# Attention's first rows ahead of the second group's combining: a change in the order of work on one Trainium2 core

## The chip, the cores and the metric

The kernel runs on one core of one Trainium2 chip, as one launch. The metric is device time in microseconds (us), the median of several runs. A core has five engines with an instruction stream of their own each: TensorE (PE) multiplies matrices and transposes, VectorE (DVE) and ScalarE (ACT) work on elements, GpSimd (POOL) does some elementwise work and indirect transfers, SyncE (SP) issues transfers. They meet only at semaphores. PEld in the profile is TensorE's loading of weights.

## The reference, cut to what matters

Four layers with residuals: a linear attention, a mixture of experts, a causal softmax attention, and the mixture again. The change lies where the first mixture ends and the causal attention begins.

```
x = x + attn_a(layernorm(x))          # x: 2 x 2048 x 256
x = x + ffn(layernorm(x))             # mixture: top 2 of 8 experts, beside a dense branch, mixed by a gate
x = x + attn_b(layernorm(x))          # this one
x = x + ffn(layernorm(x))

def attn_b(x):
    Q, K, V = x @ Wq.T + bq, x @ Wk.T + bk, x @ Wv.T + bv
    scores = Q @ K.T / 16             # within each batch, causal
    return softmax(scores) @ V @ Wo.T + bo

def ffn(x):                           # its end
    gate = sigmoid(concat(abel_out, moe_out) @ gc_w + gc_b)
    return x + abel_out * (1 - gate) + moe_out * gate
```

## The kernel before

The 4096 tokens (2 batches of 2048) lie in 32 tiles of 128 partitions by 256 channels, in the tensor xs. Four tiles are a group, so there are 8 groups, 4 to a batch. A row n of attention is one tile of 128 queries, 0 to 31; row n needs the keys and values of its batch's groups up to its own, and its own group's queries.

The attention stage first ends the mixture, group by group: the gate (`gate_in`, then an exponential on ScalarE in `open_gate`, then `gate_out`), the combining (`gather`, in two halves of six DVE instructions each: the dense part and two experts' results are added to xs), the layer norm's statistics on DVE (`statistics`), its roots on GpSimd, and `normalise` on DVE, which writes the normalised tiles.

From these come the group's **keys** (PE transposes the normalised tiles in two halves, `key_part`; the score matrix Q K' is folded into one weight, so the transposed tiles themselves serve as keys), its **values** (`value_part`, two halves) and its **queries** (`query_part`, two halves). Matrices are held as a high part and a low part so that three matmuls give the precision of one in full float32: for each half ScalarE copies the high part from PSUM (`high_keys`, `high_values`, `high_queries`), and then DVE subtracts to get the low one (`low_keys`, ...). The halves of keys, values and queries share the PSUM banks 7 and 3, so each has to be copied out before the next is written.

A row goes through: `scores` on PE, `highest` (row maximum, DVE), `exponential` (ACT), `turn` (PE transposes the probabilities, in chunks of up to four blocks), `high_shares` and `low_shares` (ACT and DVE copy the turned ones in two parts), `weigh` (PE, times the values), `finish` (DVE, divides and adds to xs). The engines' programs are written out by hand in this order and each engine takes its instructions strictly in order. The loop over n runs from 0 to 32; in its turn n each engine first takes row n - 1's turning and shares, then row n's scores, maximum and exponential, then row n - 1's weighing and finish. Into these turns the next group's work is hung: `ahead(n)` says which group g is being prepared in turn n and by which quarter q of it. Before the change every group of a batch but its first has its keys made in turn q = 1, its values in q = 2 and its queries in q = 3.

On DVE, group 0 and all of group 1's combining and statistics come before the loop; in turns 0 to 3 follow group 1's normalising and group 2's gate, combining and statistics. A query half of a group g of 1 or more waits on PE until both halves of its group's values are split (SWITCH is the second batch's first group):

```
                    if g == SWITCH:
                        pe.wait_ge(exp_ok, BT * g // GB)
                    elif g >= 1:
                        pe.wait_ge(v_ok, 2 * (g + 1))
```

The lines that the rows below name: L2068 combining, L705 to L716 statistics, L723 roots (POOL), L2077 and L2081 normalising, L2037 to L2043 the gate's first part, L2048 to L2053 its second, L2113 row maximum, L2242 exponential, L2359 turning, L2106 low shares, L2118 and L2121 finish, L2312 key transposes, L2301 every three-part matmul (scores, queries, values, weighing), L202 ScalarE's copies, L2220 its copy of queries, L2097 the low part of the values.

Of the kernel before, what the change touches and what calls it, by code (L numbers as in the profile page):

```python
# [29 lines left out]
def build(nc, d, out):  # L30
# [24 lines left out]
    with ctx:  # L55
# [1873 lines left out]
        def attention(after_it):  # L1929
# [73 lines left out]


            def ahead(n):
                g, q = n // GT + 1, n % GT
                return (g, q) if g % GB else (None, None)

            def switching(n):
                return n // BT if n % BT == 0 and n >= 1 and n < NR else 0  # L2010
# [16 lines left out]
            def vector(v):  # L2027
# [111 lines left out]
                    low_queries(0, j)  # L2139
                for h in range(2):  # L2140
                    low_values(0, h)
                gather(1, 0)
                gather(1, 1)
                statistics(1)
                for n in range(NR + 1):
                    g, q = ahead(n)
                    if n >= 1:
                        low_shares(n - 1, slice(0, 2))
                    if EARLY_FROM < n <= EARLY_FROM + EARLY:
                        after_it.early.choose(v, n - EARLY_FROM - 1)  # L2150
                    if switching(n):
                        for j in range(KC):
                            low_queries(SWITCH, j)
                        low_shares(n - 1, slice(2, None))
                        finish(n - 1)
                        highest(n)
                        for h in range(2):
                            low_values(SWITCH, h)
                    elif n < NR:
                        if g and q == 1:  # L2160
                            low_keys(g, 0)
                        if g and q == 2:
                            low_values(g, 0)
                        highest(n)
                        if g and q == 1:
                            low_keys(g, 1)
                        if g and q == 2:
                            low_values(g, 1)
                        if g and q == 3:
                            for j in range(KC):  # L2170
                                low_queries(g, j)
                        if n == BT - 1:
                            low_keys(SWITCH, 0)
                        if n >= 1:
                            low_shares(n - 1, slice(2, None))
                            if n == NR - 1:

                                v.wait_ge(pT_ps, at[n - 1, (n - 1) % BT // GT] + 1)
                                after_it.early.first_rows(v)
                            if n > EARLY_FROM:  # L2180
                                after_it.early.locate(v, n - EARLY_FROM - 1)
                            finish(n - 1)
                        if n == BT - 1:
                            low_keys(SWITCH, 1)
                    else:
                        low_shares(n - 1, slice(2, None))
                        finish(n - 1)
                    if EARLY_FROM - 1 <= n < EARLY_FROM + EARLY - 1:
                        after_it.early.rows_of(v, n - EARLY_FROM + 1)

                    now = n // GT
                    if n < NR and n % GT == 0 and now + 1 < NG:
                        normalise(now + 1)
                    if n < NR and now + 2 < NG:
                        if n % GT == 0:
                            gate_in(now + 2)
                        if n % GT == 1:
                            gate_out(now + 2)
                            gather(now + 2, 0)
                        if n % GT == 2:  # L2200
                            gather(now + 2, 1)
                        if n % GT == 3:
                            statistics(now + 2)
                    if NR - 8 <= n < NR - 1:

                        v.wait_ge(x3_ok, GT * (n - NR + 9))
                        after_it.statistics(v, n - NR + 8)

            def scalar(act):
# [47 lines left out]
                for n in range(NR + 1):  # L2257
                    g, q = ahead(n)
                    early = n - EARLY_FROM if EARLY_FROM <= n < EARLY_FROM + EARLY else None
                    if n >= 1:  # L2260
                        high_shares(n - 1, slice(0, 2))
                    if early is not None:
                        after_it.early.raise_(act, early, 0)
                    if n < NR and n % GT == 1 and n // GT + 2 < NG:
                        open_gate(n // GT + 2)
                    if switching(n):
                        for j in range(KC):
                            high_queries(SWITCH, j)
                        high_shares(n - 1, slice(2, None))
                        exponential(n)  # L2270
                        for h in range(2):
                            high_values(SWITCH, h)
                    elif n < NR:
                        if g and q == 1:
                            high_keys(g, 0)
                            high_keys(g, 1)
                        if g and q == 2:
                            high_values(g, 0)
                            high_values(g, 1)
                        if g and q == 3:  # L2280
                            for j in range(KC):
                                high_queries(g, j)
                        if n == BT - 1:
                            high_keys(SWITCH, 0)
                        if n >= 1:
                            high_shares(n - 1, slice(2, None))
                        exponential(n)
                        if n == BT - 1:
                            high_keys(SWITCH, 1)
                        if early is not None:  # L2290
                            after_it.early.raise_(act, early, 1)
                            after_it.early.residual(act, early)
                            after_it.early.logits(act, early)
                    else:
                        high_shares(n - 1, slice(2, None))

            def tensor(pe):
# [92 lines left out]
                for n in range(NR + 1):  # L2390
                    g, q = ahead(n)
                    early = n - EARLY_FROM if EARLY_FROM <= n < EARLY_FROM + EARLY else None
                    if n >= 1:
                        pe.wait_ge(exp_ok, n)
                        for c in range(min(2, (n - 1) % BT // GT + 1)):
                            turn(n - 1, c)
                        if n == NR:
                            after_it.early.turn_rows(pe, 0)
                    if early is not None:
                        after_it.early.turn(pe, early, 0)  # L2400
                    if switching(n):
                        for j in range(KC):
                            query_part(SWITCH, j)
                        weigh_row(n - 1)
                        scores(n)
                        for h in range(2):
                            value_part(SWITCH, h)
                    elif n < NR:
                        if g and q == 1:
                            key_part(g, 0)  # L2410
                        if g and q == 2:
                            value_part(g, 0)
                        scores(n)
                        if g and q == 1:
                            key_part(g, 1)
                        if g and q == 2:
                            value_part(g, 1)
                        if g and q == 3:
                            for j in range(KC):
                                query_part(g, j)  # L2420
                        if n == BT - 1:
                            key_part(SWITCH, 0)
                        if EARLY_FROM < n <= EARLY_FROM + EARLY:
                            after_it.early.rank(pe, n - EARLY_FROM - 1)
                        if n >= 1:
                            weigh_row(n - 1)
                        if early is not None:
                            after_it.early.turn(pe, early, 1)
                            after_it.early.route(pe, early)
                        if n == BT - 1:  # L2430
                            key_part(SWITCH, 1)
                    else:
                        weigh_row(n - 1)
# [69 lines left out]
```

## Time and profile before

| | |
|---|---|
| median of 3 runs | 1322.04 us (1310.57, 1322.04, 1322.39) |
| the profiled execution | 1321.78 us, its span 1320.0 us |
| PE, DVE busy in the span | 88%, 65% |
| mean granted clock of TensorE | 0.931 of full speed |
| attention begins (first gate on DVE) | 581.2 us from the span's start |

Times in the rows are microseconds from the span's start. A releaser ("<-") is the instruction whose end let the waiting one go on. The granted clock is 1.00 at 2.4 GHz and 0.50 at 1.2 GHz; a mean between them is a stretch with both.

### The profile page before, as it was taken

To read this page: it belongs to the slowest core of one execution; us is meant where nothing else is said; L and a number is where in the kernel's file an instruction comes from. 1 tells how busy PE (TensorE), PEld (TensorE's weight loads), DVE (VectorE), ACT (ScalarE), POOL (GpSimd) and SP (SyncE) were. 2 spreads that over 40 slices of the span, in tenths; PEclk is the share of its full clock that TensorE was granted. 3 is DMA by queue.
4 is the path that set the end of the run, shared out by engine and by line. 5 is a ranking of instruction groups with operands and counts; after the bars stand their busy time and mean duration, and the time that the engine had idled before them with its cause. 6 is when DMAs were issued, how large, how long until landed. Compare 5 with 4: busy or idle time off the path is not lost.

```text
span 1320.0 us, 25866 instructions
## 1 busy us (share of the span) xinstructions
PE 1166.6 (88%) x7208; PEld 1012.9 (77%) x7209; DVE 861.9 (65%) x2758; ACT 494.8 (37%) x961; POOL 415.0 (31%) x494
## 2 busy tenths in 40 slices
PE   7988968888999999945999989999994999999958
PEld 6746657776888899934789878888873889899947
DVE  6668767756666666655876667766672766666646
ACT  1104624244444444422333333343542444444435
POOL 3003116872444444410000000105573444444410
PEclk8998968779999999976999999998896999999979
DMA  9401314445444533360011100001247534433357
GB/s 295 140 8 65 128 64 156 160 161 181 133 140 138 162 96 88 93 224 0 1 49 49 49 20 30 1 1 65 97 165 240 188 120 124 120 105 111 105 189 256
DMA packets 72271, 149.15 MB, mean 113 GB/s; under 512 B 10918, under 2 KB 36210, under 8 KB 72186
## 3 DMA queue, kind: packets, MB, share of 16 engines
q1 hardware_dynamic: 51626, 92.87, 20.3%
q0 software_dynamic: 19776, 54.45, 13.7%
q8 instruction: 42, 0.69, 0.2%
q10 hardware_dynamic: 784, 0.79, 0.2%
q14 instruction: 43, 0.35, 0.1%
HBM read 82.63 MB, written 65.44 MB: 112 GB/s over the span
## 4 chain that ended last, share of the span: by engine, by line
PE 52%; issue 11%; DVE 7%; POOL 7%; DMA 5%; ACT 2%; POOLq 1%; SPq 1%; DVEq 0%; ACTq 0%
PE bank L2301 18%; PE bank L1842 6%; PE bank L1843 6%; PE bank L1844 6%; POOL slots_in L1474 4%; PE bank L1868 3%; PE bank L1706 3%; PE bank L1921 3%; DMA xh<-slots_in 2%; PE bank L2359 2%; POOL xh L1484 2%; PE bank L1851 2%; POOLq L1483 1%; POOL results L1495 1%; PE bank L2312 1%
## 5 line engine op out<-in xcount | busy, mean ns | idle before, releaser
L1842 PE MATMUL bank<-ew,rows 128*128 x852 | 298.2, 350 | 5.8 <-DVE rows L1357 3.8
L1843 PE MATMUL bank<-low_in,rows 128*128 x852 | 273.6, 321 | 0.0
L1844 PE MATMUL bank<-ew,rows 128*128 x852 | 272.2, 319 | 0.0
L1495 POOL DMA_INDIRECT results<-xh x142 | 143.2, 1009 | 293.7 <-DVE xh L1385 275.5
L1842 PEld LDWEIGHTS bank<-ew,rows 128*128 128x128 f32 x852 | 161.4, 189 | 17.0 <-issue 9.7
L1844 PEld LDWEIGHTS bank<-ew,rows 128*128 128x128 f32 x852 | 161.0, 189 | 11.4
L1673 ACT ACTIVATE xh<-bank 128x512 f32<-128x512 f32 x142 | 85.1, 599 | 219.3 <-PE bank L1844 219.3
L1843 PEld LDWEIGHTS bank<-low_in,rows 128*128 128x128 f32 x852 | 162.0, 190 | 6.2
L1394 DVE TENSOR_TENSOR rows<-bank,rows 128x512 fp32r<-128x512 f32 x142 | 98.2, 692 | 93.2 <-ACT rows L202 93.2
L1474 POOL DMA_INDIRECT slots_in<-xh,work x120 | 118.1, 984 | 78.3 <-DVE work L1236 44.7
L723 POOL TENSOR_TENSOR work<-work,mhalf 128x8 f32<-128x8 f32 x24 | 39.6, 1649 | 323.7 <-DVE work L716 311.0
L202 ACT ACTIVATE rows<-bank 128x512 fp32r<-128x512 f32 x142 | 85.1, 599 | 77.2 <-PE bank L1868 77.2
L2301 PE MATMUL bank<-values,shares 128*128 128x256 f32 x816 | 111.5, 288 | 1.9 <-DVE shares L2106 1.9
L2301 PE MATMUL bank<-keys,queries 128*128 128x512 f32 (+2 forms) x480 | 107.7, 377 | 0.0
L1706 PE MATMUL bank<-abw,work 128*128 128x8 f32 (+1 forms) x512 | 102.5, 348 | 3.9 <-ACT work L207 2.1
L2301 PEld LDWEIGHTS bank<-values,shares 128*128 128x128 f32 x816 | 101.7, 190 | 4.4 <-DVE shares L2106 3.6
L1706 PEld LDWEIGHTS bank<-abw,work 128*128 128x128 f32 x512 | 88.2, 216 | 13.8 <-ACT work L207 2.8
L2301 PEld LDWEIGHTS bank<-keys,queries 128*128 128x128 f32 x480 | 85.9, 195 | 13.6
L1378 DVE TENSOR_TENSOR xh<-bank,work 128x256 f32<-128x256 f32 x142 | 60.3, 425 | 49.8 <-issue 46.7
L1357 DVE SCALAR_TENSOR_TENSOR rows<-bank,rows 128x256 fp32r<-128x256 f32 x142 | 60.3, 424 | 41.4 <-ACT rows L207 38.0
L1484 POOL DMA_DIRECT2D xh<-slots_in x142 | 78.5, 553 | 27.8 <-issue 26.8
L1868 PE MATMUL bank<-ident,xh 128*128 128x128 f32 x568 | 85.6, 273 | 0.7 <-ACT xh L1673 0.7
(347 smaller groups left out, 2016.2 us busy)
## 6 DMA issues: line engine op xcount, KB each, us to landing
xh<-slots_in POOLq DMA_DIRECT2D x142, 129.0 KB, 2.6
low_in<-low SPq DMA_DIRECT2D x32, 512.0 KB, 5.0
xh<-results SPq DMA_DIRECT2D x14, 1032.0 KB, 5.4
dense<-ab SPq DMA_DIRECT2D x12, 512.0 KB, 7.2
xs<-in_L_attn_a_x_dram SPq DMA_DIRECT2D x4, 1024.0 KB, 8.4
ew<-in_L_ffn_ew_dram SPq DMA_DIRECT2D x2, 2048.0 KB, 13.3
ew<-in_L_ffn_ew_dram SPq DMA_DIRECT2D x4, 1024.0 KB, 14.4
low<-xh SPq DMA_DIRECT2D x8, 512.0 KB, 2.7
```

The lines of the kernel that those rows point to most:

```text
L202: return eng.activation(o, i, ACT.Copy, scale=scale)
L1394: v.tensor_tensor(f32r(q[:, 1]), bank[:, 4 + k % 2, :], q[:, 0], ALU.subtract).then_inc(hidT_ok, 1)
L1474: pool.indirect_dma_start(out=xg, out_offset=bass.IndirectOffsetOnAxis(ap=slot[:, k, t:t + 1], axis=0), in_=place[h][:, t - h * GT, :], in ...
L1484: pool.dma_start(xr[j % RING], xg[bass.ds(at, P), :]).then_inc(x_ld[j % RING], 16)
L1495: pool.indirect_dma_start(out=yg, out_offset=bass.IndirectOffsetOnAxis(ap=back[j % RING], axis=0), in_=yr[j % RING], in_offset=None).then_ ...
L1673: act.activation(hid[k % 2], bank[:, 2 + k % 2, :], ACT.Gelu).then_inc(hid_ok, 1)
L1706: last = pe.matmul(o, of[:, c, t * P:(t + 1) * P], abw[:, c, some], start=(c == 0), stop=(c == KC - 1))
L1842: pe.matmul(o, hi, f32r(high(c)), start=(c == 0), stop=False)
L1843: pe.matmul(o, hi, f32r(low(c)), start=False, stop=False)
L1844: last = pe.matmul(o, lo, f32r(high(c)), start=False, stop=(stop and c == chunks[-1]))
L1868: last = pe.transpose(bank[:, 4 + k % 2, c * P:(c + 1) * P], hid[k % 2][:, c * P:(c + 1) * P], ident[:])
L2301: last = pe.matmul(o, f32r(left(x)), f32r(right(y)), start=(start and q == 0), stop=(stop and q == 2), skip_group_check=True)
```

## The change

Group 1's first half of combining moves from ahead of the loop into turn 0, behind row 0's maximum; its second half, its statistics, group 2's first gate part and group 1's normalising go into turn 1, behind row 0's finish. Group 1's keys move from turn 1 to turn 2, its values from 2 to 3, and its queries stay in turn 3, now behind the values. Group 2's second gate part and first half of combining move to turn 2, the second half and the statistics to turn 3; ScalarE's exponential for that gate moves from turn 1 to turn 2. All later groups keep their order.

```diff
             def ahead(n):
                 g, q = n // GT + 1, n % GT
-                return (g, q) if g % GB else (None, None)
+                if n < GT:
+                    return g, {2: "k", 3: "vq"}.get(q, "")
+                return (g, {1: "k", 2: "v", 3: "q"}.get(q, "")) if g % GB else (None, "")
...
                 for h in range(2):
                     low_values(0, h)
-                gather(1, 0)
-                gather(1, 1)
-                statistics(1)
                 for n in range(NR + 1):
                     g, q = ahead(n)
...
-                        if g and q == 1:
+                        if "k" in q:
                             low_keys(g, 0)
-                        if g and q == 2:
+                        if "v" in q:
                             low_values(g, 0)
                         highest(n)
...
                     now = n // GT
-                    if n < NR and n % GT == 0 and now + 1 < NG:
+                    if n == 0:
+                        gather(1, 0)
+                    elif n == 1:
+                        gather(1, 1)
+                        statistics(1)
+                        gate_in(2)
+                        normalise(1)
+                    elif n == 2:
+                        gate_out(2)
+                        gather(2, 0)
+                    elif n == 3:
+                        gather(2, 1)
+                        statistics(2)
+                    elif n < NR and n % GT == 0 and now + 1 < NG:
                         normalise(now + 1)
-                    if n < NR and now + 2 < NG:
+                    if GT <= n < NR and now + 2 < NG:
...
-                    if n < NR and n % GT == 1 and n // GT + 2 < NG:
+                    if n < NR and n % GT == (1 if n >= GT else 2) and n // GT + 2 < NG:
                         open_gate(n // GT + 2)
...
                         scores(n)
-                        if g and q == 1:
+                        if "k" in q:
                             key_part(g, 1)
-                        if g and q == 2:
+                        if "v" in q:
                             value_part(g, 1)
-                        if g and q == 3:
+                        if "q" in q:
                             for j in range(KC):
                                 query_part(g, j)
```

The same three conditions change in the programs of ScalarE, and ahead of `highest` and `scores` as behind them.

## Rows read from the trace of the kernel before

**Rows 1.** The page, busy time of each engine (share of the span, instructions).

```profile
PE 1166.6 (88%) x7208; PEld 1012.9 (77%) x7209; DVE 861.9 (65%) x2758; ACT 494.8 (37%) x961; POOL 415.0 (31%) x494
```

**Rows 2.** By stretch: us; busy PE, PEld, DVE, ACT, POOL; granted clock; DMA, GB/s.

```profile
608.00:616.40 8.40, 0.00 (x0) 0.00 (x0) 7.75 (x25) 0.44 (x2) 0.59 (x1) 0.69 0.00 0
...
623.60:625.00 1.40, 1.36 (x7) 1.36 (x8) 1.30 (x7) 0.38 (x1) 0.00 (x0) 0.54 0.00 0
...
649.10:657.70 8.60, 8.60 (x66) 8.02 (x65) 6.73 (x17) 3.06 (x6) 0.00 (x0) 1.00 0.00 1
```

**Rows 3.** Timeline, 608 to 620: start, us, engine, line, operation [idle before <-releaser].

```profile
608.45 4.83 DVE L2068 SCALAR_TENSOR_TENSOR xs<-ab,work,xs 128x256 f32<-128x256 f32 x12
...
615.64 0.28 DVE L2113 TENSOR_REDUCE work<-bank 128x1 f32<-128x128 f32 x1
...
616.47 0.48 PE L2359 MATMUL bank<-ident,xh 128*128 128x128 f32 x1 [8.52 <-ACT xh L2242]
...
617.48 0.16 DVE L2077 SCALAR_TENSOR_TENSOR work<-work 128x4 f32<-128x4 f32 x1 [1.55 <-POOL work L723]
...
619.11 1.12 PE L2312 MATMUL bank<-ident,work 128*128 128x128 f32 x4 [2.17 <-DVE work L2081]
```

**Rows 4.** The chain that ended last, 619 to 624: start, us, what.

```profile
619.11 1.12 PE bank L2312 x4
620.23 1.28 PE bank L2301 x6
...
621.64 0.87 PE bank L2312 x4
...
623.64 0.69 PE bank L2359 x2
```

**Rows 5.** Timeline of DVE, 618 to 628.

```profile
618.97 0.16 DVE L2037 TENSOR_TENSOR work<-ew,work 128x8 f32<-128x8 f32 x1
...
619.70 0.28 DVE L2106 TENSOR_TENSOR shares<-bank,shares 128x128 fp32r<-128x128 f32 x1
...
621.68 0.42 DVE L2113 TENSOR_REDUCE work<-bank 128x1 f32<-128x256 f32 x1
...
623.77 0.15 DVE L2118 RECIPROCAL work<-work 128x1 f32<-128x1 f32 x1
...
624.36 0.16 DVE L2048 TENSOR_SCALAR work<-work 128x4 f32<-128x4 f32 x1
...
625.04 2.46 DVE L2068 SCALAR_TENSOR_TENSOR xs<-ew,work,xs 128x256 f32<-128x256 f32 x6
```

**Rows 6.** The chain that ended last, 627 to 636.

```profile
627.47 0.77 PE bank L2301 x6
...
629.73 0.68 ACT xh L2242 x2
630.45 0.55 PE bank L2359 x3
631.00 1.38 PE bank L2301 x6
...
632.45 2.84 PE bank L2301 x12
```

**Rows 7.** Timeline of all engines, 629 to 641.

```profile
629.23 0.60 ACT L202 ACTIVATE values<-bank 128x512 fp32r<-128x512 f32 x1 [2.28 <-PE bank L2337]
...
629.86 0.69 DVE L2097 TENSOR_TENSOR values<-bank,values 128x512 fp32r<-128x512 f32 x1 [0.96 <-ACT values L202]
...
635.31 0.69 ACT L2220 ACTIVATE queries<-bank,qbias 128x512 fp32r<-128x512 f32 x1 [0.69 <-PE bank L2301]
...
640.35 1.69 PE L2301 MATMUL bank<-values,shares 128*128 128x256 f32 x12 [0.81 <-DVE shares L2106]
```

**Rows 8.** PE alone by stretch, second batch: us, PE busy, granted clock, DMA.

```profile
772.00:775.00 3.00, 0.21 (x2) 1.00 0.00 0
775.00:778.00 3.00, 3.00 (x16) 0.51 0.00 0
```

More of the change, by code:

```diff
@@ L2273, in scalar @@
                     elif n < NR:
-                        if g and q == 1:
+                        if "k" in q:
                             high_keys(g, 0)
                             high_keys(g, 1)
-                        if g and q == 2:
+                        if "v" in q:
                             high_values(g, 0)
                             high_values(g, 1)
-                        if g and q == 3:
+                        if "q" in q:
                             for j in range(KC):
@@ L2408, in tensor @@
                     elif n < NR:
-                        if g and q == 1:
+                        if "k" in q:
                             key_part(g, 0)
-                        if g and q == 2:
+                        if "v" in q:
                             value_part(g, 0)
                         scores(n)
-                        if g and q == 1:
+                        if "k" in q:
                             key_part(g, 1)
-                        if g and q == 2:
+                        if "v" in q:
                             value_part(g, 1)
-                        if g and q == 3:
+                        if "q" in q:
                             for j in range(KC):
```

## The prediction

> **What bounds the kernel now.** I read the page's busy times first, then the stretches around the change, then the chain that ended last, and last the instructions of that stretch in order of time. The page says that TensorE (PE) is busy for 88% of the span and VectorE (DVE) for 65% [rows 1]; as an average over stages this does not say which of them the first attention rows wait for. The stretches do [rows 2]: from 608.0 to 616.4 us PE does nothing while DVE is busy 7.75 of 8.40 us, and from 649.1 on PE is busy without a gap. So the start of attention is a DVE stage, and from row 5 or so it is a PE stage. The timeline shows what PE waits for [rows 3]: twelve combining instructions of group 1 from 608.45, its statistics, and only at 615.64 the row maximum of row 0, whose scores PE had done before the stretch began. The softmax follows (PE's turning of row 0 starts at 616.47, after 8.52 us of waiting), and group 1's key transposes at 619.11. The diff changes the order of exactly this stretch; the number of instructions on every engine stays the same. What counts is therefore when a late point of the stretch is reached, after which everything is as before. I take PE's weighing of row 3, at 640.35 [rows 7], and call it W. Behind it no event of attention is tied to an absolute time (the loads of groups 2 and 3 were issued long before, the next one waits for group 3's combining, GpSimd only takes the roots behind the statistics), and PE is soon full [rows 2], so a shift of W should be a shift of the end.
>
> **Row 0 first.** DVE is free at 608.45 [rows 3] in both kernels. The maximum of row 0 now goes there, and the time from it to PE's turning is 616.47 - 615.64 = 0.83, so row 0 is turned at 609.3 and not at 616.5. PE then does the scores of row 1 in the hole, until about 610.6. DVE goes from the maximum on to the first half of group 1's combining (2.40, below), row 0's low shares (0.28) and row 1's maximum (0.42), which ends at 611.7 [rows 5]; PE weighs row 0 from 611.4 to 611.8 and turns row 1 from about 612.3 to 612.9. All of that is work that PE did behind 619.11 before.
>
> **What it costs group 1.** The chain from 608.45 to the key transposes was 10.66 us: twelve combines, statistics, GpSimd's roots, normalising [rows 3]. The chain now also holds what row 0 and row 1 need of DVE: two maxima (0.28 and 0.42), row 0's low shares (0.28), and row 0's finish, 624.36 - 623.77 = 0.59 [rows 3, 5]. That is 1.57, less 0.08 each time two of them overlap at their ends as the rows show: 1.3 us. The gate of group 2, which also moves ahead of normalising, costs nothing: it takes 619.70 - 618.97 = 0.73 [rows 5] and lies in DVE's wait for GpSimd's roots, 1.55 us in the trace [rows 3]; were that wait gone it would cost the 0.73. GpSimd has nothing else here. ScalarE's opening of that gate moves to row 2, ahead of the key copies; its input is ready 2 us before them, so nobody waits. So the key transposes start at 620.4 (bounds 619.9 to 621.0, from all four costs half hidden or not overlapped at all).
>
> **Rows 2 and 3 up to the queries.** PE has by then been idle again since 612.9, so I take its clock to be at the lower level, as it was behind the 8.4 us hole of before. At that level [rows 4] key half 0 takes 1.12; scores of row 1 took 621.64 - 620.23 = 1.41, of which 1.28 for six matmuls, and those of row 2, with 384 columns for 256, take 1.28 x 1.5 + 0.13 = 2.05; key half 1 takes 0.87 and its copy on ScalarE 0.60 [rows 7]: 625.06. Row 2's exponential takes 0.68 [rows 6]; its turning starts at 625.8. The clock came back at about 624.9 in the trace (a mean of 0.54 from 623.6 to 625.0 [rows 2] is 0.5 with full speed in the last 0.1 us), 5.8 us after 619.11; the same from 620.4 is 626.2, so I charge 0.2 for it. From there at full clock: turning 0.55, a half of the values 1.76 (627.47 to the copy at 629.23), scores of row 3 632.45 - 631.00 = 1.45, the second half of the values 1.76 [rows 6, 7]. That is 631.3, with the 0.2 631.5.
>
> **The new wait.** Queries of group 1 used to come one row behind the values and found them long copied. Now they come right behind them, and the PE program makes a query wait until both halves are split: copy 0.60 on ScalarE, subtraction 0.69 on DVE [rows 7], with the hand-overs 1.4 us in which PE stands, with the weighing of row 2 queued behind. The queries start at 632.9 and take 2.84 [rows 6]; the second query copy starts at 635.7, against 635.31 in the trace [rows 7]. So up to here the change has given nothing and lost 0.4 us: one row's work was done early (scores 1.41, turning 0.69, weighing half of 1.28, or 2.7 us at the low clock [rows 4]), and 1.3 at the keys, 0.64 for the wider scores and 1.4 at the queries took it back.
>
> **Row 3's tail on DVE.** From the second query copy to W the trace has 640.35 - 635.31 = 5.04: low queries, finish of row 2, statistics of group 2, low shares of row 3, and then the weighing. In the changed kernel the second half of group 2's combining comes between that finish and the statistics, because group 2's combining was pushed back by a row. It is six instructions, 2.46 busy [rows 5], or 2.40 from start to start with their ends overlapped. DVE is in order and has nothing left to wait for there, so the 2.40 lie on the path: the low shares of row 3 come that much later, and behind them W, row 4's maximum and everything else. W = 635.7 + 5.04 + 2.40 = 643.15, **2.8 us late**. The profiled execution took 1321.78 us at a span of 1320.0; with 2.8 it is 1324.6. It lies 0.26 below the median of the three runs, so I say 1324.6 for the median too.
>
> **Bounds of the unknown.** The clock between 620.4 and 631 is not in the trace. Were it full from the start, half of 1.12 + 2.05 + 0.87 and the 0.2 would go: W is 0.6 late. Were it low until the second half of the values began (five more us at half speed, of which some 2.5 are lost), W is 5 late. I take the trace's own return time. With the 0.5 either way of the keys, 0.1 to 5.5. Below nothing the sum doesn't reach, since even at full clock the 2.40 stay.
>
> **Rivals.** First, *the clock falls again before W*. PE has row 4's scores done at about 639.9 (640.35 less its 0.81 of waiting, plus the 0.4) and then waits some 3 us for the low shares, against 0.81 us before [rows 7]. The nearest row is in the second batch: PE was busy 0.21 of 3.00 us from 772 to 775, and the clock was 0.51 from 775 to 778 [rows 8]. If the same happens here, the weighing of row 3, the turning of row 4 and the key transposes behind it run at 1.2 GHz: the weighing's 1.69 again [rows 7] and some 0.2 for the turning, hence the shift grows to 4.7 and the time to 1326.5. Against it: PE works right up to that wait, and the clock of 608 held on for a while before it fell, as a mean of 0.69 between the levels 1.0 and 0.5 says.
>
> The Trainium skill's "TensorE: Matmul & The Clock Gate", section "HAM oscillation — how this bites in real kernels", says that waits between bursts of matmuls throttle the clock again, so that the next burst starts at half rate. By that rule the change opens one hole while it closes another; the rows at 775 agree, and whether this hole is long enough no row shows.
>
> Second, *the clock stays up in the first hole*, because PE now has work at 609.3 to 610.6, 611.4 to 611.8 and 612.3 to 612.9 where it had none. Then W is 0.6 late and the time 1322.4. Against it speaks that 612.9 to 620.4 is still 7.5 us without work, and a hole of 8.4 brought the clock down.
>
> Third, on the other side, *row 3's tail is covered*: if DVE gets through the second half of group 2's combining and the statistics while PE still does queries and row 2's weighing, the 2.40 and the 1.4 at the queries go, and what is left is the row done in the hole, 2.7 less 1.3: 1.4 less, 1320.4. It decides at one point, whether the statistics of group 2 end on DVE before ScalarE has copied row 3's shares, about 638. The program's order speaks against it: the combining stands behind row 2's finish, which needs the queries' PE work done.
>
> That the change does not do what it says I leave out: the order is the program's text, on in-order engines.
>
> **How the numbers follow.** The forecast has 0.42 (1324.6, own range 1322.4 to 1327), the clock falling before W 0.25 (1326.5), the clock staying up 0.13 (1322.4), the covered tail 0.1 (1320.4). The last 0.1 is for what does not belong to the change: the three runs lie between 1310.57 and 1322.39, 11.8 us apart, over four times my sum. A measurement of this kernel can tell about 1% (13 us) from no change, and none of the cases reaches it. The range runs from the lowest run plus the lower cases, 1312, to the highest run plus 5.5 and a little of the same spread, 1330. Faster by over 1% gets 0.03, slower 0.04, both from the spread alone; within 1% 0.93.
>
> **What would show it.** In the changed profile: row 0's maximum right behind 608.5 and its turning near 609.3; group 1's key transposes 1.0 to 1.8 us later, counted from the values' last subtraction; a PE wait of about 1.4 us between the second half of the values and the first query; PE waiting about 3 us for the low shares of row 3; statistics of group 2 directly behind six combines. The sum is wrong if the transposes are on time, if no PE wait stands at the queries, or if the shift of W does not reappear at the end of attention. The clock in 613 to 626 and 640 to 646 tells the first two rivals apart.

## The result, and the profile after

The changed kernel took 1325.74 us (median of 20 runs, 1317.64 to 1331.86), the kernel before 1320.31 in the same comparison (20 runs, 1310.57 to 1323.14). The ratio is 1.0043 with a 95% interval of 1.0023 to 1.0063, or some 3 to 8 us on 1320. The forecast was 2.8 us slower; the direction held, and the size measured is about twice that.

The profiled execution of the changed kernel is a quick one: 1317.87 us at a span of 1316.2, less than the profiled execution of before. The page's first part has the same work as in [rows 1], and no more:

```profile
PE 1159.5 (88%) x7208; PEld 1006.7 (76%) x7209; DVE 861.0 (65%) x2758; ACT 494.4 (38%) x961; POOL 414.4 (31%) x494
```

So the two spans can't be subtracted. Attention had begun earlier in this execution, by work the change does not touch: VectorE's last subtraction of group 0's values, the last thing both programs have in common, starts at 604.21, against 607.84 in the trace of before. I therefore count every time below from that instruction, and call it V. In the trace of before row 3 is weighed (W of the prediction) at V + 32.51, and the finish of row 15, the last of the first batch, starts at V + 160.04. In the changed one it is V + 35.99 and V + 165.61: **3.48 us late at W, 5.57 at row 15**.

From the timeline of the kernel before: V, the scores of row 5 and the finish of row 15.

```profile
607.84 0.69 DVE L2097 TENSOR_TENSOR values<-bank,values 128x512 fp32r<-128x512 f32 x1 [0.98 <-ACT values L202]
...
644.59 2.33 PE L2301 MATMUL bank<-keys,queries 128*128 128x512 f32 x12
...
767.88 0.48 DVE L2121 SCALAR_TENSOR_TENSOR xs<-bank,work,xs 128x256 f32<-128x256 f32 x1 [1.79 <-PE bank L2301]
```

The timeline of the changed kernel, all engines, from V on (start, us, engine, line, operation, idle before and releaser). The same operations of the kernel before stand here above and in [rows 3] and [rows 7], with line numbers 3 to 13 lower:

```profile
604.21 0.69 DVE L2100 TENSOR_TENSOR values<-bank,values 128x512 fp32r<-128x512 f32 x1 [0.98 <-ACT values L202]
604.82 0.28 DVE L2116 TENSOR_REDUCE work<-bank 128x1 f32<-128x128 f32 x1
605.01 2.46 DVE L2071 SCALAR_TENSOR_TENSOR xs<-ab,work,xs 128x256 f32<-128x256 f32 x6
...
605.65 0.33 PE L2372 MATMUL bank<-ident,xh 128*128 128x128 f32 x1 [1.32 <-ACT xh L2255]
...
608.84 0.48 DVE L2124 SCALAR_TENSOR_TENSOR xs<-bank,work,xs 128x256 f32<-128x256 f32 x1 [0.77 <-PE bank L2314]
609.24 2.46 DVE L2071 SCALAR_TENSOR_TENSOR xs<-ab,work,xs 128x256 f32<-128x256 f32 x6
...
617.54 1.12 PE L2325 MATMUL bank<-ident,work 128*128 128x128 f32 x4 [8.19 <-DVE work L2084]
...
629.63 0.70 PE L2314 MATMUL bank<-keys,whigh 128*128 128x512 f32 x2 [1.50 <-DVE values L2100]
...
634.65 2.45 DVE L2071 SCALAR_TENSOR_TENSOR xs<-ew,work,xs 128x256 f32<-128x256 f32 x6
...
637.14 1.40 DVE L705 BATCH_NORM_STATS2 work<-xs 128x6 f32<-128x256 f32 x4
...
640.20 1.68 PE L2314 MATMUL bank<-values,shares 128*128 128x256 f32 x12 [3.31 <-DVE shares L2109]
...
644.79 4.08 PE L2314 MATMUL bank<-keys,queries 128*128 128x512 f32 x12
...
769.82 0.48 DVE L2124 SCALAR_TENSOR_TENSOR xs<-bank,work,xs 128x256 f32<-128x256 f32 x1 [1.77 <-PE bank L2314]
```

Row 0 is indeed turned at once (V + 1.44, for V + 8.63 before). Then every new wait of the prediction is there: VectorE goes through two maxima, a subtraction and a finish between its combines, and group 1's key transposes come at V + 13.33 for V + 11.27; PE stands 1.50 us ahead of the first query; and it stands 3.31 us for row 3's shares, which lie on VectorE behind six combines and the statistics of group 2. The scores of row 5 are the surprise in size: twelve matmuls of the same shape as before take 4.08 us, and took 2.33 in the trace of before.

The granted clock shows why. By stretch, PE alone (us, busy time, clock, DMA), around W at 640.20:

```profile
640.20:641.20 1.00, 1.00 (x8) 1.00 0.00 0
641.20:642.00 0.80, 0.80 (x7) 0.86 0.00 0
642.00:648.00 6.00, 5.16 (x18) 0.50 0.01 3
648.00:650.00 2.00, 2.00 (x17) 0.85 0.00 0
```

PE ran at 2.4 GHz when it began to weigh row 3, and fell to 1.2 GHz within two microseconds, for more than six. That is the prediction's first rival, and it is the 2.1 us between 3.48 at W and 5.57 at row 15. The place is another than the rival's: it charged most of the loss to the weighing of row 3, which here still took 1.68 us, and 1.75 of it came with the scores of row 5.

### The profile page after: what moved, and what is told of

It reads as the page before. It is cut to its first block, busy times and chain, and to the rows that moved or that the text cites. A ratio compares the mean times of both kernels' runs of the same rounds, so it can differ in the third digit from the quotient of the medians.

```text
span 1316.2 us, 25866 instructions
## 1 busy us (share of the span) xinstructions
PE 1159.5 (88%) x7208; PEld 1006.7 (76%) x7209; DVE 861.0 (65%) x2758; ACT 494.4 (38%) x961; POOL 414.4 (31%) x494
## 4 chain that ended last, share of the span: by engine, by line
PE 51%; issue 11%; POOL 8%; DVE 7%; DMA 6%; ACT 2%; POOLq 1%; SPq 1%; DVEq 0%; ACTq 0%
PE bank L2314 18%; PE bank L1842 7%; PE bank L1843 6%; PE bank L1844 6%; POOL slots_in L1474 5%; PE bank L1868 3%; DMA xh<-slots_in 3%; PE bank L1921 3%; PE bank L2372 2%; PE bank L1706 2%; PE bank L1851 2%; POOL xh L1484 1%; POOLq L1483 1%; DVE xs L2071 1%; POOL work L723 1%
## 5 line engine op out<-in xcount | busy, mean ns | idle before, releaser
L1706 PE MATMUL bank<-abw,work 128*128 128x8 f32 (+1 forms) x512 | 95.2, 331 | 3.9 <-ACT work L207 2.1
L1706 PEld LDWEIGHTS bank<-abw,work 128*128 128x128 f32 x512 | 83.2, 205 | 12.1 <-ACT work L207 2.8
```

Source lines behind the costliest of these rows:

```text
L1706: last = pe.matmul(o, of[:, c, t * P:(t + 1) * P], abw[:, c, some], start=(c == 0), stop=(c == KC - 1))
```

## The experiments

All are counted from V as above. "Late" is against the trace of the kernel before. The ratios go by the runs of each group against the kernel before in the same group; with some ten runs of a kernel that lie up to 17 us apart they tell about 0.3%, so the traces carry the argument and the ratios say whether it agrees.

```
kernel         keys   first query   W     late at W   row 15   late   ratio, 95% interval
before         11.27  24.42        32.51     -        160.04     -    -
changed        13.33  25.42        35.99    3.48      165.61    5.57  1.0043 (1.0023 to 1.0063)
again          12.94  25.25        35.84    3.33      164.64    4.60  1.0040 (1.0010 to 1.0070)
qwait          12.93  23.53        34.47    1.96      164.03    3.99  1.0033 (1.0005 to 1.0060)
gather_early   12.92  25.08        33.16    0.65      160.64    0.60  1.0012 (0.9984 to 1.0041)
fill_late      12.93  25.09        35.67    3.16      163.24    3.20  1.0036 (1.0009 to 1.0062)
fill_first     13.16  23.54        34.16    1.65      162.66    2.62  1.0022 (0.9990 to 1.0054)
both           12.96  23.37        32.23   -0.28      159.70   -0.34  1.0005 (0.9977 to 1.0033)
row0_alone     11.48  23.93        32.03   -0.48      159.53   -0.51  0.9990 (0.9964 to 1.0017)
hidden_row     11.48  25.06        33.15    0.64      160.62    0.58  1.0001 (0.9971 to 1.0031)
before_fill    11.28  22.46        30.56   -1.95      158.04   -2.00  1.0015 (0.9984 to 1.0045)
hidden_fill    11.48  22.01        30.09   -2.42      157.53   -2.51  0.9992 (0.9961 to 1.0023)
both_fill      12.93  21.56        30.42   -2.09      157.86   -2.18  0.9983 (0.9952 to 1.0015)
```

**again** is the changed kernel once more.

> The changed kernel once more. Counted from the last subtraction of group 0's values on VectorE, the kernel before weighed row 3 after 32.51 us and finished row 15 after 160.04; the changed one after 35.99 and 165.61. Theory A (order): the first distance comes again within 0.5 us, since it is set by the order of VectorE's work, and the second is 3.5 us above the kernel before's if TensorE's clock holds at row 4, 5.6 if it falls. Rival B (clock): the first distance itself moves by a microsecond or more from one execution to the next. Time 1325.7, or 1.004 of the kernel before.

W came again at 35.84, within 0.15. The keys are 0.39 earlier than in the first trace, and a single row accounts for that: VectorE's wait in row 0's finish for PE's weighing was 0.77 us there, when the clock was already low at the weighing, and 0.38 here. The clock fell again, this time 0.2 us ahead of W, so that the weighing took 2.93 us and not 1.68:

```profile
646.60:647.00 0.40, 0.00 (x0) 0.90 0.00 0
647.00:647.80 0.80, 0.66 (x3) 0.50 0.00 0
```

```profile
647.14 2.93 PE L2314 MATMUL bank<-values,shares 128*128 128x256 f32 x12 [3.31 <-DVE shares L2109]
```

It came back sooner, so that 1.3 us were added up to row 15, where the first trace had 2.1. Theory A holds for W; what differs from one execution to the next is the low stretch around and behind it, and the lateness of 4.60 at row 15 lies between the two values that theory A named.

**qwait** takes the wait at the queries away. Half 0 of the queries lies in bank 7, which half 0 of the values used, half 1 in bank 3.

```diff
                     elif g >= 1:
-                        pe.wait_ge(v_ok, 2 * (g + 1))
+                        pe.wait_ge(v_ok, 2 * g + 1 + j)
```

> As the changed kernel, but a query half waits only for the value half that lies in its own bank. Theory A: the wait of 1.50 us ahead of the first query goes to under 0.1, the second query copy and the weighing of row 3 come 1.5 us earlier (34.5 us from the values' last subtraction). Rival: the wait was hidden, because VectorE's queue sets row 3's tail; then the weighing stays at 36.0. Time 1324 by A, 1325.7 by the rival.

The first query follows with no wait, and W is at 34.47: 1.4 earlier than in the repeated run, as theory A had it. The wait was on the path. PE still waits 3.29 us ahead of W, and the clock falls there.

**gather_early** moves one piece of VectorE's list.

```diff
+                        if n == 3:
+                            gather(2, 1)
                         if "q" in q:
                             for j in range(KC):
                                 low_queries(g, j)
...
                     elif n == 3:
-                        gather(2, 1)
                         statistics(2)
```

> As the changed kernel, but the second half of group 2's combining stands ahead of the low queries of row 3, where VectorE waited 2.53 us, and not behind row 2's finish. Theory A: nearly all of its 2.4 us leaves the path: the weighing of row 3 at 33.6 us from the values' last subtraction, TensorE's wait ahead of it at 0.9 and not 3.31 us, and with that the clock holds at row 4, so row 15 is finished at 161.2. Rival: the low queries come later by the same amount and nothing is won, 36.0. Time 1321.5 by A, 1325.7 by the rival.

VectorE in the changed kernel, between the values and the queries:

```profile
628.79 0.69 DVE L2100 TENSOR_TENSOR values<-bank,values 128x512 fp32r<-128x512 f32 x1 [0.63 <-ACT values L202]
632.01 0.75 DVE L2094 SCALAR_TENSOR_TENSOR queries<-bank,qbias,queries 128x512 fp32r<-128x512 f32 x1 [2.53 <-ACT queries L2233]
```

and in this one:

```profile
627.09 0.69 DVE L2100 TENSOR_TENSOR values<-bank,values 128x512 fp32r<-128x512 f32 x1 [0.62 <-ACT values L202]
627.70 2.46 DVE L2071 SCALAR_TENSOR_TENSOR xs<-ew,work,xs 128x256 f32<-128x256 f32 x6
630.31 0.75 DVE L2094 SCALAR_TENSOR_TENSOR queries<-bank,qbias,queries 128x512 fp32r<-128x512 f32 x1 [0.16 <-ACT queries L2234]
...
636.01 1.69 PE L2315 MATMUL bank<-values,shares 128*128 128x256 f32 x12 [0.80 <-DVE shares L2109]
```

Six combines that filled 2.46 us on the path now fill a wait of 2.53; the queries' subtraction still has 0.16 to wait, so they cost nothing. The last row is PE: its wait ahead of W is 0.80 and not 3.31. W is 2.7 earlier than in the repeated run (2.5 of it between the first query and W, where this move lies, and 0.2 ahead of the first query), and the clock holds at 1.00, so that nothing is added up to row 15. One moved call gives back most of the loss: 1.0012, not to be told from no change.

**fill_late** asks whether the wait ahead of W is what brings the clock down.

```diff
+                        if n == 4:
+                            for _ in range(26):
+                                pe.transpose(bank[:, 7, 0:P], ident[:], ident[:])
                         if n >= 1:
                             weigh_row(n - 1)
```

> As the changed kernel, with 26 transposes of the identity into the free PSUM bank 7 ahead of row 3's weighing, so that TensorE works for most of its 3.31 us wait there. It computes the same. Theory that the wait brings the clock down: the weighing of row 3 stays at 36.0 us from the values' last subtraction, the granted clock is 1.00 up to row 6, and row 15 is finished at 163.5 instead of 165.6. Rival, that the clock falls for what lay before it: 165.6 and a fall at row 4 as before. Time 1323.7 or 1325.7.

```profile
640.76 3.01 PE L2440 MATMUL bank<-ident 128*128 128x128 f32 x26
644.22 1.70 PE L2314 MATMUL bank<-values,shares 128*128 128x256 f32 x12 [0.46 <-DVE shares L2109]
```

```profile
644.20:654.00 9.80, 8.35 (x62) 1.00 0.01 2
```

W stays (35.67), the clock is 1.00 for the ten microseconds behind it, and the lateness at row 15 is that at W, 3.20 for 3.16. What was added behind W in the changed kernel, 2.1 us in the first trace and 1.3 in the second, was the wait's, by way of the clock. The ratio, 1.0036, is not apart from the changed kernel's.

**fill_first** fills the first hole of the changed kernel instead.

```diff
+                        if n == 2:
+                            for _ in range(64):
+                                pe.transpose(bank[:, 7, 0:P], ident[:], ident[:])
                         if "k" in q:
                             key_part(g, 0)
```

> As the changed kernel, with 64 transposes of the identity into the free PSUM bank 7 ahead of group 1's key transposes, so that TensorE works through most of the long first hole. It computes the same. If the clock is the only cost that the hole leaves, keys, scores and weighing behind it run at full speed: by half of 1.12 + 2.05 + 0.87 the weighing of row 3 comes 2.0 us earlier, 33.9 us from the values' last subtraction and not 35.8; the key transposes themselves stay at 12.9. Rival: VectorE's order sets these rows, and the weighing stays within 0.5 of 35.8. Time 1323.5 or 1325.

W at 34.16, 1.7 earlier; 2.0 was expected, and 0.2 of the difference is that the filling ended late and held the keys up (13.16). With the clock up through this stretch the changed order is still 1.65 late, and the wait ahead of W is 3.30 and brings the clock down as before. The 1.65 is against the kernel before with its own clock low; against that kernel with its waits filled (before_fill below, W at 30.56) the changed order is 3.60 late at W.

**both** puts the two mended places together.

> As the changed kernel, with a query half waiting only for the value half in its own bank and with the second half of group 2's combining ahead of row 3's low queries. Theory A: the combining now ends after the first query copy, so the two gains overlap; the low queries end 0.7 us earlier than with the combining moved alone, and row 3 is weighed at 32.4 us from the values' last subtraction, as in the kernel before (32.5). Rival that the gains add: 31.7. Time 1320, that of the kernel before.

W at 32.23: the gains overlap, as expected, and the changed order is then level with the kernel before. The row done in the hole pays for the later keys, and no more. With the clock up in both orders it comes out the same: 30.42 (both_fill below) for 30.56.

**row0_alone** is the kernel before with the first part of the change alone.

```diff
-                gather(1, 0)
-                gather(1, 1)
-                statistics(1)
                 for n in range(NR + 1):
...
                     now = n // GT
+                    if n == 0:
+                        gather(1, 0)
+                        gather(1, 1)
+                        statistics(1)
```

> The kernel before with one part of the change alone: row 0's maximum goes ahead of group 1's combining, all of group 1's keys, values and queries stay in turns 1, 2 and 3. Theory A: VectorE's chain to the key transposes grows by the maximum, 0.2 us (11.5 us from the values' last subtraction for 11.27), and row 3 is weighed at 32.7 for 32.51: no difference in time. Rival: row 0 ahead is the change's gain and the rest its loss, so that row 3 is weighed a microsecond earlier, 31.5. Time 1320.3 or 1319.3.

The keys are 0.21 late, as theory A said; W is 0.48 early, halfway to the rival. Neither number explains that alone. PE by stretch, from the maximum to W:

```profile
610.00:620.80 10.80, 0.33 (x1) 0.66 0.00 0
620.80:623.20 2.40, 2.35 (x12) 0.50 0.00 0
623.20:641.40 18.20, 15.67 (x101) 0.99 0.00 1
```

In this execution the clock came back some 2.8 us after the key transposes began at 620.85; in the trace of before it took 5.8 from the same point [rows 2, 4]. Half of those 3.0 us is more than the 0.7 that W gained against theory A, so the clock can account for it, and a single trace doesn't say whether row 0's place made it come back sooner. That stays open; in time there is no difference (0.9990).

**hidden_row** is another order for the same idea; its edit is shown against the changed kernel, without the line that takes the gate's exponential on ScalarE from its old place. Row 0's maximum goes first; in VectorE's wait for GpSimd come row 0's low shares, row 1's maximum and group 2's gate; PE does row 1's scores and row 0's weighing in the hole and the keys behind them, still in turn 1. Values and queries stay where they were.

```diff
-                    return g, {2: "k", 3: "vq"}.get(q, "")
+                    return g, {2: "v", 3: "q"}.get(q, "")
...
                         highest(n)
+                        if n == 1:
+                            gate_in(2)
+                            normalise(1)
+                            for c in range(KC):
+                                low_keys(1, c)
...
                         exponential(n)
+                        if n == 1:
+                            open_gate(2)
+                            for c in range(KC):
+                                high_keys(1, c)
...
                         if n >= 1:
                             weigh_row(n - 1)
+                        if n == 1:
+                            for c in range(KC):
+                                key_part(1, c)
...
                     if n == 0:
                         gather(1, 0)
+                        gather(1, 1)
+                        statistics(1)
                     elif n == 1:
-                        gather(1, 1)
-                        statistics(1)
-                        gate_in(2)
-                        normalise(1)
-                    elif n == 2:
                         gate_out(2)
                         gather(2, 0)
+                    elif n == 2:
+                        gather(2, 1)
                     elif n == 3:
-                        gather(2, 1)
                         statistics(2)
```

> Another order: row 0's maximum ahead of group 1's combining; row 0's low shares, row 1's maximum and group 2's gate lie in VectorE's wait for GpSimd's roots (1.55 us); TensorE does row 1's scores and row 0's weighing in the hole and the keys of group 1 behind them, still in turn 1; values in turn 2 and queries in turn 3 as in the kernel before. Theory A, that the shift is what VectorE's chain gains in work outside waits: key transposes at 11.6 us from the values' last subtraction, no wait at the queries, none at the tail, and the row done in the hole comes off: row 3 weighed at 31.2 for 32.51. Rival, that work in the hole gives nothing whatever the order: 32.5. Time 1319 or 1320.3.

The keys are 0.21 late for a whole row done ahead, as planned, and yet W is 0.64 late. PE by stretch:

```profile
608.90:619.70 10.80, 2.13 (x11) 0.61 0.00 0
619.70:628.20 8.50, 7.45 (x30) 0.50 0.01 2
628.20:641.40 13.20, 11.51 (x70) 0.99 0.00 0
```

The clock stayed at 1.2 GHz for 8.5 us after the key transposes, and values and scores went by at half speed. The expectation had reckoned with the clock of the trace of before, and missed by 2 us. It led to the last three runs, which hold the clock up in three orders and compare these at one clock.

**before_fill**, **hidden_fill** and **both_fill** are the kernel before, hidden_row and both with transposes of the identity in PE's waits ahead of group 1's keys, as in fill_first (70 + 16, 50 + 20 and 7 + 62 of them).

> The kernel before with TensorE kept working through its two waits at the start of attention: 70 transposes of the identity into the free PSUM bank 7 ahead of row 0's turning (a wait of 8.5 us) and 16 ahead of group 1's key transposes (2.2 us). It computes the same. If the low clock behind the hole is what the hole costs, the clock is 1.00 from the values on and half of what lay at the low clock on the path comes off: row 3 weighed at 30.3 us from the values' last subtraction for 32.51, time 1318. Rival, VectorE's order is the bound there: 32.5 and 1320.3.

> The order with one row in the hole and group 1's keys still in turn 1, with TensorE kept working: 50 transposes of the identity ahead of row 0's weighing (5.8 us of waiting) and 20 ahead of the key transposes (2.1). It lost 0.6 us against the kernel before because its clock came back 3 us later. If that was all, the hole's work shows now: row 3 weighed at 29.3 us from the values' last subtraction, 1.0 ahead of the kernel before with its holes filled. Rival, that VectorE's combining and statistics set row 3 as soon as the clock doesn't: 30.3, the same as that one. Time 1317 or 1318.

> The changed kernel with its two faults mended (a query half waits for its own bank alone, group 2's second half of combining ahead of the low queries) and with TensorE kept working in the first hole: 62 transposes of the identity ahead of the keys, 7 ahead of row 0's weighing. The key transposes stay at 12.9 to 13.2 us from the values' last subtraction, and row 3 is weighed at 30.5 for 32.23 without the filling, with the clock at 1.00 behind it. Rival: VectorE's order holds it at 32. Time 1318.5 or 1320.

In all three the granted clock is 1.00 from V + 2 to V + 52, and W comes at 30.56, 30.09 and 30.42. The kernel before gains 1.95 by it (2.2 expected), both 1.8 (1.7 expected), and hidden_row 3.1. That puts hidden_fill 0.47 ahead of before_fill, halfway between the microsecond expected and the nothing of its rival. PE by stretch from the key transposes to W, in before_fill, hidden_fill and both_fill:

```profile
619.40:638.70 19.30, 16.67 (x109) 1.00 0.00 1
611.60:630.20 18.60, 15.52 (x99) 1.00 0.00 1
616.10:633.50 17.40, 15.39 (x97) 1.00 0.00 1
```

And PE ahead of W in these three:

```profile
638.76 1.69 PE L2301 MATMUL bank<-values,shares 128*128 128x256 f32 x12 [0.81 <-DVE shares L2106]
```

```profile
630.23 1.69 PE L2321 MATMUL bank<-values,shares 128*128 128x256 f32 x12 [0.81 <-DVE shares L2109]
```

```profile
633.59 1.68 PE L2315 MATMUL bank<-values,shares 128*128 128x256 f32 x12 [1.07 <-DVE shares L2109]
```

In each of them PE still waits for VectorE's shares. That does not make the whole stage VectorE's. The chain that ended last, in before_fill:

```profile
619.48 0.66 PE bank L2312 x4
...
630.85 2.85 PE bank L2301 x12
...
634.31 0.78 ACT xh L2242 x2
635.12 0.16 DVE work L2118
...
638.12 0.60 DVE shares L2106
```

Up to the key transposes at 619.48 it lies on VectorE, with GpSimd's roots (11.28 of the 30.56 us from V to W), and again from 635.12 on (3.64). In the 15.6 us between, it lies on TensorE and ScalarE, and no VectorE instruction stands in it; this is the part that the clock lengthens. In both_fill the last VectorE part is longer, from the values on. So work done early by PE can come off the middle part only. In hidden_fill it came off in part: from the keys to W it took 18.61 us, for 19.28 in before_fill; 0.20 of that gain was lost ahead of the keys. With row 1's scores already done, PE came sooner to group 1's values and stood there for the keys' low parts:

```profile
614.29 0.39 PE L2321 MATMUL bank<-whigh,keys 128*128 128x256 f32 x1 [1.36 <-DVE keys L2090]
```

These are single traces. All three kernels have ratios whose intervals hold 1; two microseconds are 0.15%, too little for ten or twelve runs of this kernel to show, and none of them can be called faster than the kernel before.

## Why the prediction was right in sign, and half the size

**The stage.** That the start of attention waits for VectorE held, up to group 1's keys and again for the last microseconds ahead of W. Between them the prediction added up TensorE's and ScalarE's work, and the chain of before_fill has it so.

**The keys.** 1.3 us later was the term, 2.06 measured in the first trace and 1.65 in the next ones. The four VectorE operations cost what was said; what was left out is VectorE's own wait in row 0's finish, 0.77 or 0.38 us, since PE's weighing had only then got its shares. An operation that joins a chain brings its waits along.

**Rows 2 and 3.** From keys to first query the prediction had 632.9 - 620.4 = 12.5 us; the first trace has 12.09 and the second 12.31. The clock came back 3.8 and 5.6 us after the key transposes began, for the 5.8 charged, the query wait was 1.50 for the 1.4 said, and qwait showed that it is on the path.

**The tail.** From second query copy to W 5.04 + 2.40 = 7.44 was predicted; the changed trace has 640.20 - 632.67 = 7.53, and gather_early took the 2.4 away by moving it. W was therefore to be 2.8 late and was 3.48, 3.33 and 3.16 in the three traces of this order with nothing taken from the path (the changed kernel, again, fill_late). Most of that difference is the keys'.

**The step that failed** is the chance given to the first rival. The prediction saw that PE would wait some 3 us ahead of W, found the nearest row to it [rows 8], priced the fall at 1.9 us and the sum with it at 4.7, and gave it 0.25 against 0.42 for a clock that holds. Of the twelve traces above that show W besides the kernel before's, four have a wait of 3.3 us there (changed, again, qwait, fill_first), and in all four the clock fell, between 0.2 us ahead of W and 1.6 behind it; in the eight others the wait is 0.46 to 1.08, and in none did it fall. The argument against it, that PE works right up to that wait, counted for nothing. With the fall the lateness at row 15 is 4.60 and 5.57 in the two traces of the changed kernel, near the 4.7 of that rival and inside the 3 to 8 us of the ratio. That it is so near is in part luck: W was later than the rival's 2.8, and the low clock cost 1.3 and 2.1 us where the rival said 1.9. The Trainium skill's "TensorE: Matmul & The Clock Gate", section "HAM oscillation — how this bites in real kernels", describes such bursts and waits, with the next burst at half rate. The trace agrees for the wait of 3.31 us, after which the clock fell to 0.50; after the one of 1.50 us ahead of the queries it stayed at 1.00, up to 636.9 in the rows below.

By stretch, changed kernel (us; busy PE, PEld, DVE, ACT, POOL; granted clock; DMA, GB/s):

```profile
609.40:617.50 8.10, 0.00 (x0) 0.00 (x0) 6.77 (x27) 0.57 (x2) 1.63 (x1) 0.50 0.00 0
...
629.60:636.90 7.30, 6.89 (x38) 5.76 (x38) 4.22 (x10) 2.64 (x5) 0.00 (x0) 1.00 0.00 0
```

**The other rivals.** The clock did not stay up in the first hole: 0.50 from 609.4 to 617.5 in the changed trace, although PE worked in pieces before. The tail was not covered, for the reason given. That it can be covered, by one moved call, the prediction did not see.

**Open.** Behind row 15 the traces part again, by another fall or none at the same places: the last row is 2.56 late in the first trace of the changed kernel and 4.17 in the second. How far the time at the end is the stage's and how far these later falls' was not taken apart. The prediction took a shift of W for a shift of the end, and the single traces do not show that: counted from V, the end of the span is 0.17 us earlier than before in the first trace of the changed kernel and 1.24 later in the second. What lies behind the last row takes 379.6 to 384.5 us in the thirteen traces, whatever the order, and longest in that of the kernel before. That the changed kernel is slower as a whole rests on its runs, in two comparisons (1.0043 and 1.0040).

## What to carry to other kernels

Work pulled ahead into an engine's idle hole brought half a microsecond at most here, where the hole is another engine's list being worked off: ask what the filler adds to that list, waits included, what the list pushes out at its other end, and which wait stands right behind the hole. Before a group's work is moved back by a step, look where its tail lands; a place where the in-order engine already waits, as VectorE did for the queries, takes it for nothing. And where a change opens a wait on TensorE, look for a row with a wait of that length, and count the slow stretch that follows there: behind the 3.3 us of this kernel it added 1.0 to 2.1 us up to row 15 in four traces.

## What the runs showed of the hardware

The clock's return behind the first hole did not repeat: from the start of the key transposes it took 3.8 and 5.6 us in the two executions of the changed kernel, 5.8 in the kernel before, about 2.8 in row0_alone and 8.6 in hidden_row. Filling the waits ahead of the keys was worth 1.7 us at W in the changed kernel, 1.8 in both, 1.95 in the kernel before and 3.1 in hidden_row, about as much as the changed order lost (3.2 to 3.5). Transposes of the identity into a free bank held the clock at 1.00 through waits of up to 8.5 us, at 0.11 us each (70 of them in 7.82 us). Where they ended too late, in fill_first, they held the keys up by 0.2 us; in the other traces they delayed nothing that the rows show.
